# A softmax-attention layer whose five engine programs are written out for all 16 elements instead of looping over pairs

## Chip, cores and metric

The kernel runs on one core of one Trainium2 chip. The metric is the device time of one execution in microseconds (us), lower is better. Before the change the median of three executions is 1973.63 us (1973.22 to 1978.65).

## What is computed

The reference is a two-layer model on 16 batch elements of 512 tokens with 256 channels, in float32. Layer 0 is the one that the change touches:

```python
mod = (_silu(L0_c) @ L0_wmod).reshape(16, 6, 1, -1)
h = _layernorm(x) * (1 + ca) + sa
q, k, v = (split_heads(h @ w.T) for w in (q_w, k_w, v_w))     # 16 heads of 16
scores = where(causal, q @ k.T * 16 ** -0.5, -inf)
x = x + ga * ((softmax(scores) @ v) @ o_w.T)
h = _layernorm(x) * (1 + cb) + sb
x = x + gb * (gelu(h @ W1) @ W2)                              # W1, W2 composed from top-32 low-rank parts
```

Layer 1 (linear attention and a linear map with a low-rank addition) follows and is left alone.

## The kernel before

The program has four stages one after the other: a setup (modulation vectors, composed FFN weights), the softmax attention of layer 0, its FFN, and layer 1. In the trace the attention runs from about 150 to about 965 us, the FFN to about 1350 us, layer 1 to the end.

One batch element is the unit of the attention stage. All five engines have a hand-written order for it: `body(b, par, half_b)`, eight head pairs `p` of five units `u`, 40 slots. In each slot TensorE (PE) computes a unit of plain scores (L766) for the row maxima, a unit of transposed scores (L781), and in some slots a piece of a neighbouring element's work: projections (L826, L835), output projection (L852), transposes (L237, L806, L810, L843), attention times values (L797). VectorE (DVE) takes the maxima of the plain scores (L675). The maxima are transposed by PE (L806), copied by ScalarE (ACT) into `mrow` (L626), and sent by a small DMA that ACT itself issues (L630) into a row of `pack`; the transposed scores need that row. ACT takes the exponentials (L583), GpSimd (POOL) masks the diagonal blocks (L560). SyncE (SP) copies the split projections into `pack` by 12 transfers for each group of four heads (L468) and loads and stores the elements. The work of several elements overlaps: element b+1 is projected and element b-1 is finished while the scores of element b are computed. Elements are double buffered, so even and odd elements differ in the code (`par`).

The elements are driven by the helper `bodies`, each engine for itself. For n = 16 and `first=2`, bodies -1, 0 and 1 are written out, then one loop (`e.Fori`, L101) with two bodies in it runs (16 - 2 - 2) // 2 = 6 times, for elements 2 to 13, and bodies 14, 15 and 16 are written out:

```python
pairs = max(0, (n - first - ahead) // 2)
for b in range(-1, first):
    body(b, b % 2, b // 2)
if pairs:
    with e.Fori(0, pairs) as i:
        for b in (first, first + 1):
            body(i * 2 + b, b % 2, i + b // 2)
for b in range(first + 2 * pairs, n + 1):
    body(b, b % 2, b // 2)
```

In the loop the element's number is in a register, so a wait on a semaphore compares with a value that is computed first: by ALU_OP and FUSED_REGOPS instructions of the engine's own sequencer, at L581 on ACT and L662 on DVE for instance. In a written-out body it compares with a constant. The FFN calls `bodies` too, with its own default of `first=2`, and layer 1 has a helper of its own with a loop at L87.

Of the kernel before, what the change touches and what calls it, by code (L numbers as in the profile page):

```python
# [46 lines left out]
def since(e, sem, n):  # L47

    if not isinstance(n, int) or n > 0:
        e.wait_ge(sem, n)  # L50
# [42 lines left out]
def bodies(e, n, body, ahead=2, first=2):  # L93
# [14 lines that stand above are left out]
def valid(b, n):  # L108
    return not isinstance(b, int) or 0 <= b < n
# [193 lines left out]
def softmax_and_ffn_phase(nc, m, n, x_in, x_mid, x_out, weights, norm, gates, gates1, consts, late, summed, sums_stored,  # L303
# [106 lines left out]
    def exps_done(e, b, unit):  # L410

        for i in range(2):
            since(e, s[f"exp{i}_done"], 20 * b + (unit + 2 - i) // 2)

    def pair_of(b, p):

        return (b, p - 2) if p >= 2 else (b - 1, p + 6)
# [5 lines left out]
    def head(p, gi):  # L423
        return 2 * p + gi

    def at_end(b, k):

        return isinstance(b, int) and b == k
# [16 lines left out]
    with nc.Block() as block:  # L445

        @block.sync
        def _(e):
            def store(b):
                e.wait_ge(s["x_done"], 2 * (b + 1))  # L450
                e.dma_start(x_mid[b], xres).then_inc(s["stored"], 16)

            def fill(bt, G):
                c = G // 2

                since(e, s["st_ready"], 40 * (bt - 1) + 10 * G + 10)
                e.sem_inc(s["filling"], 1)
                if isinstance(bt, int) and bt == 0:
                    e.wait_ge(s["pads_set"], 2 * (G + 1))
                e.wait_ge(s["qk_lo_done"], 4 * bt + 2 * c + 2)  # L460
                for i in range(HEADS4):
                    hd, hh = head(2 * G + i % 2, i // 2), HEADS4 * (G % 2) + i
                    src = split[HD * hh:HD * hh + HD, :, c, :].bitcast(F32)
                    for r, qv, kv in ((0, QH, KH), (1, QH, KL), (2, QL, KH)):
                        at = ROWS * (i % 2) + HD * r
                        dst = pack[at:at + HD, :, hd, :].bitcast(F32)
                        planes = slice(qv, kv + 1, kv - qv)
                        e.dma_start(dst, src[:, planes]).then_inc(s[f"packed{G}"], 16)  # L468

            def body(b, par, half_b):  # L470
                if valid(b + 2, n):
                    norm.load(e, b + 2)
                if at_end(b, n - 2):
                    e.wait_ge(s["stored"], 16)
                    e.wait_ge(norm.s["normed"], T * n)
                    ffn.norm.load(e, 0)
                if at_end(b, n - 1):
                    e.wait_ge(s["qk_ready"], 4 * n)
                    ffn.load_sums(e, 0)
                for p in range(8):  # L480
                    if p == 5 and at_end(b, n - 1):
                        e.wait_ge(s["pv_ready"], 4 * (n - 1))
                        ffn.load_sums(e, 1)
                    if p == 3 and at_end(b, n):

                        e.wait_ge(s["st_ready"], 40 * n)
                        e.wait_ge(s["stored"], 16 * 2)
                        ffn.res.load(e, 0, 0, 0)
                        ffn.res.load(e, 1, 1, 0)
                    if p == 1 and valid(b - 2, n):  # L490
                        store(b - 2)
                    if p == 2 and valid(b - 1, n):
                        if isinstance(b, int) and b == 1:
                            e.wait_ge(sums_stored, 32)
                        since(e, s["stored"], 16 * (b - 1))
                        e.dma_start(xres, x_in[b - 1]).then_inc(s["xres_loaded"], 16)

                        since(e, s["gated_done"], 2 * (b - 1))
                        e.dma_start(gate[:], gates[ds(b - 1, 1), :].to_broadcast([P, D])).then_inc(s["gate_loaded"], 16)
                    if p % 2 == 0:  # L500
                        bt, G = (b + 1, p // 2 - 2) if p >= 4 else (b, p // 2 + 2)
                        if valid(bt, n):
                            fill(bt, G)

            bodies(e, n, body, first=2)
            store(n - 1)
            ffn.sync(e)

        @block.gpsimd
        def _(e):  # L510
            def pads(G):
                heads = slice(HEADS4 * G, HEADS4 * G + HEADS4)
                e.memset(pack[0:MAX_ROW, :, heads, :].bitcast(F32), 0.0).then_inc(s["pads_set"], 1)
                e.wait_ge(s["pads_set"], 2 * G + 1)
                e.memset(pack[MAX_ROW:P, 1, heads, :].bitcast(F32), 1.0).then_inc(s["pads_set"], 1)
                e.wait_ge(s["pads_set"], 2 * G + 2)

            e.memset(neg_mask[:], 0.0).then_inc(s["ones_set"], 1)
            e.wait_ge(s["ones_set"], 1)
            e.affine_select(out=neg_mask[:, S - P:S], in_=neg_mask[:, S - P:S], compare_op=ALU.is_ge, fill=NEG,  # L520
                            base=0, pattern=[[-1, P]], channel_multiplier=1).then_inc(s["ones_set"], 1)
            e.wait_ge(s["ones_set"], 2)
            e.memset(mcol[:], 0.0).then_inc(s["ones_set"], 1)
            e.wait_ge(s["ones_set"], 3)
            for G in range(2):
                pads(G)

            def rest():
                for G in range(2, 4):
                    pads(G)  # L530
                for i in range(2):
                    e.memset(vaug[i][:, :, :, HD:32], 1.0).then_inc(s["ones_set"], 1)
                    e.wait_ge(s["ones_set"], i + 4)

            def add(b, i):
                e.wait_ge(s["gated_done"], 2 * b + i + 1)
                half = xres[:, 2 * i:2 * i + 2, :]
                e.tensor_tensor(half, half, gated[:, 2 * i:2 * i + 2, :], ALU.add).then_inc(s["x_done"], 1)

            def body(b, par, half_b):  # L540
                if isinstance(b, int) and b == 0:
                    rest()
                for p in range(8):
                    if p == 5 and valid(b + 2, n):
                        norm.rsqrt(e, b + 2)
                    if p == 5 and at_end(b, n - 2):
                        ffn.norm.rsqrt(e, 0)
                    bp, q = pair_of(b, p)
                    if valid(bp, n):

                        rows = pT[q // 2 % 2][:, q % 2, :]
                        for i, part in enumerate((rows[:, 0:2048].rearrange("p (a x) -> p a x", a=4)[:, :, 0:P],
                                                  rows[:, 0:2048].rearrange("p (a x) -> p a x", a=2)[:, :, 640:640 + P],
                                                  rows[:, 2048:2560].rearrange("p (a x) -> p a x", a=2)[:, :, 0:P])):
                            if i != 1:

                                exps_done(e, bp, 5 * q + (3 if i == 0 else 4))

                                e.sem_inc(s["masking"], 1)
                            e.affine_select(out=part, in_=part, pattern=[[0, part.shape[1]], [1, P]],  # L560
                                            compare_op=ALU.is_ge, fill=0.0, base=0,
                                            channel_multiplier=-1).then_inc(s["masked"], 1)
                    if p == 1 and valid(b - 2, n):
                        add(b - 2, 1)
                    if p == 7 and valid(b - 1, n):
                        e.wait_ge(s["xres_loaded"], 16 * b)
                        add(b - 1, 0)

            bodies(e, n, body, first=2)
            add(n - 1, 1)  # L570
            ffn.gpsimd(e)

        @block.scalar
        def _(e):
# [76 lines left out]
                                since(e, s["o_ready"], 2 * bb)  # L651
                                e.activation(aT[0][:, part, :], bank[:], ACT.Copy).then_inc(s["aT_hi_done"], 1)

            bodies(e, n, body, first=2)
            ffn.scalar(e)

        @block.vector
        def _(e):
# [85 lines left out]
                                            gate[:].rearrange("p (o d) -> p o d", o=1).to_broadcast([P, 2, D]),  # L744
                                            ALU.mult).then_inc(s["gated_done"], 1)

            bodies(e, n, body, first=2)
            ffn.vector(e)

        @block.tensor  # L750
        def _(e):
# [134 lines left out]
                                e.wait_ge(s["max_done"], 40 * n)  # L886
                                ffn.down_tile(e, 0, 0, 0)

            bodies(e, n, body, first=2)
            ffn.tensor(e)  # L890


# [1128 lines left out]
```

## Time and profile before

| | us |
|---|---|
| median of three executions | 1973.63 (1973.22 to 1978.65) |
| profiled execution, its device time | 1977.43 |
| span of the profile in it | 1975.6 |
| PE busy | 1870.4 (95%) |
| PE weight loads busy | 1514.4 (77%) |
| DVE busy | 1397.6 (71%) |
| ACT busy | 1067.3 (54%) |
| POOL busy | 545.0 (28%) |
| attention stage, first score matmul of element 0 to that of the last unit of element 15 | 149.6 to 963.5 |

The profile is one execution. Busy time is the union of an engine's instructions in a stretch; PE and PEld are matmuls and weight loads of the same engine and overlap. "Idle before" names what released the engine; "issue" means that it waited for nothing that the profile shows. PEclk is the share of TensorE's full clock that was granted. Instructions of a sequencer alone (waits, register arithmetic, branches) count as no busy time and carry a q behind the engine's name.

### The profile page before, as it was taken

The page shows a single profiled execution, that of the slowest core. Times are in us where ns is not written, and L with a number is a line of the kernel's source. Part 1 is how long each engine was busy: PE and PEld are TensorE (multiplying, and loading weights), DVE is VectorE, ACT ScalarE, POOL GpSimd, SP SyncE. Part 2 cuts the span into 40 slices and gives each one's busy share as a digit, 9 for nine tenths or more (in the row PEclk, how much of TensorE's full clock was granted, in tenths as well). Part 3 has the DMA queues.
Part 4 walks back from the last instruction along what each step waited for, and adds up shares of the span by engine and source line. Part 5 has one row for each costly group of instructions (what it writes and reads, how often), then busy time and mean ns, then how long its engine had stood idle before and what let it go on. Part 6 is the DMA issues. An engine that isn't in the chain of part 4 may idle for free. (4 is left out here: it accounts for less than half of the span.)

```text
span 1975.6 us, 50062 instructions
## 1 busy us (share of the span) xinstructions
PE 1870.4 (95%) x16538; PEld 1514.4 (77%) x16538; DVE 1397.6 (71%) x4193; ACT 1067.3 (54%) x2005; POOL 545.0 (28%) x802
## 2 busy tenths in 40 slices
PE   7988999999999999999899999996999999999995
PEld 5876677677777677776589999995788888888885
DVE  5547788788878787888566666665576767767663
ACT  3534666666666666666533333332566656566662
POOL 0033222222222222223212111112133343433423
PEclk9997999999999999999999999998999999999998
DMA  8955454454544444455231111101211111110101
GB/s 216 239 137 90 91 100 98 95 98 98 99 95 97 95 98 95 97 101 109 76 129 43 53 53 42 42 22 51 68 41 56 36 69 35 57 46 35 58 26 46
DMA packets 72434, 159.61 MB, mean 81 GB/s; under 512 B 17918, under 2 KB 25559, under 8 KB 71767
## 3 DMA queue, kind: packets, MB, share of 16 engines
q1 hardware_dynamic: 70230, 157.35, 33.4%
q8 instruction: 57, 0.93, 0.2%
q10 hardware_dynamic: 2048, 0.53, 0.1%
q14 instruction: 99, 0.80, 0.1%
HBM read 79.62 MB, written 27.33 MB: 54 GB/s over the span
## 5 line engine op out<-in xcount | busy, mean ns | idle before, releaser
L675 DVE CUSTOM_DVE_ANT_0 soft_nat<-soft_nat,soft_neg_mask 128x512 f32<-128x512 f32 (+3 forms) x1024 | 480.3, 515 | 123.4 <-PE soft_nat L766 105.5
L583 ACT ACTIVATE soft_pT<-soft_st 128x512 f32<-128x512 f32 x640 | 375.2, 600 | 295.2 <-PE soft_st L781 282.1
L560 POOL TENSOR_SCALAR_AFFINE_SELECT soft_pT<-soft_pT 128x256 f32<-128x256 f32 (+1 forms) x384 | 177.7, 484 | 581.8 <-ACT soft_pT L583 543.9
L781 PE MATMUL soft_st<-soft_pack 97*128 97x512 f32 (+3 forms) x1024 | 295.9, 351 | 20.2 <-DMA soft_pack<-soft_mrow 9.6
L766 PE MATMUL soft_nat<-soft_pack 96*128 96x512 f32 (+3 forms) x1024 | 284.5, 340 | 9.1 <-DVE soft_mcol L675 4.8
L766 PEld LDWEIGHTS soft_nat<-soft_pack 96*128 96x128 f32 x1024 | 178.0, 194 | 63.3 <-issue 32.5
L781 PEld LDWEIGHTS soft_st<-soft_pack 97*128 97x128 f32 x1024 | 166.1, 191 | 56.2 <-ACT soft_pT L583 29.3
L1795 ACT ACTIVATE soft_g<-soft_st 128x512 f32<-128x512 f32 x128 | 76.3, 597 | 214.3 <-PE soft_st L1816 214.0
L797 PE MATMUL soft_pv<-soft_pT,soft_vaug 128*32 128x512 f32 (+3 forms) x2048 | 169.8, 450 | 1.5 <-ACT soft_oT L598 1.5
L675 DVE DVE_READ_ACCUMULATOR2_ANT soft_mcol<- 128x1 f32 x1024 | 145.4, 142 | 0.0
L1108 POOL TENSOR_SCALAR_AFFINE_SELECT lin_pT<-lin_pT 128x512 f32<-128x512 f32 x128 | 79.0, 638 | 238.4 <-ACT lin_pT L1134 238.2
L797 PEld LDWEIGHTS soft_pv<-soft_pT,soft_vaug 128*32 128x32 f32 x2048 | 54.6, 111 | 103.3 <-issue 97.6
L1802 DVE CAST soft_ffn_g_hi<-soft_g 128x512 fp32r<-128x512 f32 x128 | 58.3, 456 | 103.1 <-ACT soft_g L1795 103.0
L1245 DVE TENSOR_TENSOR lin_pT<-lin_st,lin_tri 128x512 f32<-128x512 f32 x128 | 82.0, 682 | 49.2 <-PE lin_st L1334 49.2
L1834 PE MATMUL soft_nat<-soft_ffn_w_hi,soft_ffn_g_hi 128*128 128x256 f32 x384 | 108.3, 282 | 1.2 <-DVE soft_ffn_w_lo L1787 1.2
L1834 PE MATMUL soft_nat<-soft_ffn_w_hi,soft_ffn_g_lo 128*128 128x256 f32 x384 | 108.4, 282 | 0.0
L1834 PE MATMUL soft_nat<-soft_ffn_w_lo,soft_ffn_g_hi 128*128 128x256 f32 x384 | 108.3, 282 | 0.0
L1804 DVE TENSOR_TENSOR soft_ffn_g_lo<-soft_g,soft_ffn_g_hi 128x512 fp32r<-128x512 f32 x128 | 103.2, 806 | 4.4
L1134 ACT ACTIVATE lin_pT<-lin_st 128x512 f32<-128x512 f32 x128 | 69.7, 599 | 42.2 <-PE lin_st L1334 42.1
L1139 ACT ACTIVATE lin_oT<-lin_pv 128x512 f32<-128x512 f32 x64 | 37.9, 592 | 97.8 <-PE lin_pv L1369 97.8
L217 POOL TENSOR_TENSOR soft_ffn_ln_rstd<-soft_ffn_ln_veps,top_minus_half 128x4 f32<-128x4 f32 x16 | 18.5, 1158 | 230.1 <-DVE soft_ffn_ln_veps L213 230.1
L1834 PEld LDWEIGHTS soft_nat<-soft_ffn_w_hi,soft_ffn_g_hi 128*128 128x128 f32 x384 | 72.9, 190 | 6.8 <-issue 1.4
(260 smaller groups left out, 4504.2 us busy)
## 6 DMA issues: line engine op xcount, KB each, us to landing
soft_pack<-soft_split SPq DMA_DIRECT2D x768, 64.0 KB, 2.4
set_raw<-in_ab SPq DMA_DIRECT2D x64, 320.0 KB, 15.0
top_ln_x<-x_after SPq DMA_DIRECT2D x17, 512.0 KB, 4.1
top_ln_x<-in_x SPq DMA_DIRECT2D x16, 512.0 KB, 3.6
soft_late<-in_x SPq DMA_DIRECT2D x16, 512.0 KB, 3.9
x_after<-soft_late SPq DMA_DIRECT2D x16, 512.0 KB, 2.9
soft_ffn_x<-x_after SPq DMA_DIRECT2D x16, 512.0 KB, 4.0
x_after<-soft_ffn_x SPq DMA_DIRECT2D x16, 512.0 KB, 2.9
```

Of the source, the lines that this page charges most:

```text
L560: e.affine_select(out=part, in_=part, pattern=[[0, part.shape[1]], [1, P]], compare_op=ALU.is_ge, fill=0.0, base=0, channel_multiplier=-1) ...
L583: e.activation(dst, bank[:], ACT.Exp, scale=float(HD) ** -0.5).then_inc(s[f"exp{i}_done"], 1)
L675: mm = e.tensor_tensor_reduce(bank[:, at:at + keys], bank[:, at:at + keys], neg_mask[:, S - keys:S], 1.0, LOWEST, ALU.add, ALU.max, cols[: ...
L766: mm = e.matmul(bank[:, at:at + keys], pack[0:MAX_ROW, 0, hd, P * t:P * t + P], pack[0:MAX_ROW, 1, hd, 0:keys], start=(i == 0), stop=True, ...
L781: mm = e.matmul(bank[:, at:at + S - P * t], pack[0:rows, 1, hd, P * t:P * t + P], pack[0:rows, 0, hd, P * t:S], start=True, stop=True, ski ...
L797: mm = e.matmul(pv[32 * hd:32 * hd + 32, P * j:S], vaug[par][:, j, 4 * G + hd, :], pT[G % 2][:, sl, at:at + S - P * j], start=(j == 0), st ...
L1108: e.affine_select(out=rows, in_=rows, pattern=[[0, T], [1, P]], compare_op=ALU.is_ge, fill=0.0, base=0, channel_multiplier=-1).then_inc(s[ ...
L1134: e.activation(pT[part % 2][:, i, :], st[i][:], ACT.Copy).then_inc(s["copied_act"], 1)
L1245: e.tensor_tensor(pT[part % 2][:, i, :].rearrange("p (t x) -> p t x", t=T), st[i][:].rearrange("p (t x) -> p t x", t=T), tri[:].rearrange( ...
L1795: e.activation(self.g32[:, j % 2, :], self.up[j % 2][:], ACT.Gelu_apprx_tanh).then_inc(s["gelu_done"], 1)
L1804: e.tensor_tensor(g[1][:, r, :], self.g32[:, j % 2, :], g[0][:, r, :].bitcast(F32), ALU.subtract).then_inc(s["g_lo_done"], 1)
L1834: mm = e.matmul(bank[:, t % 2 * D:(t % 2 + 1) * D], self.g[z][:, j % self.RING, t * P:(t + 1) * P], self.w[1][a][:, j, :], start=(i == 0 a ...
```

## The change

All five calls in the attention stage pass `first=n` in place of `first=2`. The number of loop passes becomes max(0, (16 - 16 - 2) // 2) = 0, so no loop is made, and bodies -1 to 15 come from the first `for` and body 16 from the last. The order of the work, the tiles, the transfers and the waits of each body stay as they are; only their operands are constants.

```diff
@@ block.sync, @@ -502
-            bodies(e, n, body, first=2)
+            bodies(e, n, body, first=n)
@@ block.gpsimd, @@ -566
-            bodies(e, n, body, first=2)
+            bodies(e, n, body, first=n)
@@ block.scalar, @@ -651
-            bodies(e, n, body, first=2)
+            bodies(e, n, body, first=n)
@@ block.vector, @@ -744
-            bodies(e, n, body, first=2)
+            bodies(e, n, body, first=n)
@@ block.tensor, @@ -886
-            bodies(e, n, body, first=2)
+            bodies(e, n, body, first=n)
```

## Rows read from the trace of the kernel before

**Rows 1.** The page, part 1: busy us, share of the span, instructions.

```profile
PE 1870.4 (95%) x16538; PEld 1514.4 (77%) x16538; DVE 1397.6 (71%) x4193; ACT 1067.3 (54%) x2005; POOL 545.0 (28%) x802
```

**Rows 2.** Line L766 alone, the plain scores: min/median/max ns, first and last start.

```profile
L766 PE MATMUL soft_nat<-soft_pack x1024: 218/340/793, 149.6 to 963.5; 96*128 96x512 f32 x43, 96*128 96x256 f32 x43, 96*128 96x384 f32 x43, 96*128 96x128 f32 x42
```

**Rows 3.** Busy time by stretch: elements 1, 2, 3, 4, 5, 6, 8 and 14.

```profile
core 0: us, PE busy (x) PEld busy (x) DVE busy (x) ACT busy (x) POOL busy (x), PEclk, DMA share, GB/s
...
201.40:253.30 51.90, 49.72 (x371) 36.22 (x370) 41.35 (x161) 32.95 (x67) 13.21 (x28) 1.00 0.47 86
253.30:302.90 49.60, 49.33 (x370) 36.23 (x369) 41.30 (x158) 32.49 (x66) 14.66 (x29) 1.00 0.51 100
302.90:352.50 49.60, 49.27 (x370) 36.29 (x369) 41.31 (x158) 32.45 (x66) 14.84 (x29) 1.00 0.51 100
352.50:405.70 53.20, 51.26 (x371) 36.82 (x370) 41.57 (x158) 32.25 (x66) 14.84 (x29) 0.97 0.47 93
405.70:455.80 50.10, 49.39 (x370) 36.23 (x369) 41.40 (x158) 32.50 (x66) 14.69 (x29) 1.00 0.51 98
455.80:507.30 51.50, 49.64 (x371) 36.42 (x370) 41.44 (x158) 32.50 (x66) 14.85 (x29) 1.00 0.49 96
...
557.20:609.80 52.60, 50.95 (x371) 36.79 (x370) 41.62 (x158) 32.36 (x66) 14.78 (x29) 0.97 0.47 94
...
864.50:914.10 49.60, 49.40 (x371) 36.26 (x369) 41.33 (x158) 32.51 (x66) 14.87 (x29) 1.00 0.53 108
```

**Rows 4.** The same view: elements 4 to 13 together, loop passes 2 to 6.

```profile
352.50:864.50 512.00, 501.08 (x3682) 365.15 (x3681) 414.51 (x1580) 324.47 (x660) 147.88 (x281) 0.99 0.49 96
```

**Rows 5.** Who waited for whom in element 4: us in total, times, longest.

```profile
DVE soft_nat L675 <- issue: 2.2, 1, 2.2
...
ACT soft_pT L583 <- issue: 2.2, 1, 2.2
PE soft_st L781 <- ACT soft_pT L583: 1.5, 1, 1.5
```

**Rows 6.** Instructions in order of time at the start of element 4: start, us.

```profile
355.53 0.60 ACT L583 ACTIVATE soft_pT<-soft_st 128x512 f32<-128x512 f32 x1 [2.20 <-issue]
...
356.18 0.79 PE L781 MATMUL soft_st<-soft_pack 97*128 97x512 f32 x1 [1.52 <-ACT soft_pT L583]
```

**Rows 7.** Busy time and granted clock just behind the start of elements 4, 6.

```profile
356.00:359.50 3.50, 3.32 (x19) 1.06 (x19) 3.15 (x10) 2.36 (x6) 0.00 (x0) 0.53 0.64 110
...
459.30:462.80 3.50, 3.24 (x29) 2.18 (x30) 3.10 (x9) 2.66 (x7) 0.00 (x0) 1.00 0.65 112
```

**Rows 8.** DMA queues in elements 2 and 3 (253.3 to 352.5): packets, MB.

```profile
q8 instruction: 6, 0.10, 0.4%
...
q14 instruction: 9, 0.07, 0.2%
```

**Rows 9.** DMA queues in elements 4 to 13 (352.5 to 862).

```profile
q1 hardware_dynamic: 28796, 48.53, 48.8%
q10 hardware_dynamic: 1264, 0.33, 0.3%
q14 instruction: 55, 0.45, 0.3%
```

**Rows 10.** Line L101, PE's loop branch, in attention and FFN: ns min/median/max.

```profile
L101 PEldq COMPARE_BRANCH  x12: 76/208/231, 350.8 to 1308.8; - x12
```

**Rows 11.** Line L581, ACT's register arithmetic ahead of its waits.

```profile
L581 ACTq ALU_OP  x462: 35/35/44, 254.0 to 862.7; - x154
```

**Rows 12.** Waits in element 14 (864.5 to 914.1).

```profile
PEld soft_pv L797 <- issue: 6.1, 23, 0.3
```

**Rows 13.** Waits in element 3 (302.9 to 352.5).

```profile
PEld soft_pv L797 <- issue: 6.0, 23, 0.3
```

**Rows 14.** Waits in element 1 (201.4 to 253.3).

```profile
PE soft_st L781 <- DMA soft_pack<-soft_mrow: 2.1, 5, 0.7
```

**Rows 15.** Waits in element 5 (405.7 to 455.8).

```profile
PE soft_st L781 <- DMA soft_pack<-soft_mrow: 0.5, 1, 0.5
```

## The prediction, made before the changed kernel was built or run

> **What bounds the kernel now.** I read the busy shares first: PE is busy for 95% of the span, the next engine, DVE, for 71% [rows 1]. The chain that ended last covers only the last 20 us of layer 1, so it says nothing of the attention stage, and I went by stretches instead. The plain scores of L766 are 64 matmuls for each element, 1024 in all [rows 2], so the start of every 64th is where PE begins a new element, and the differences are the element times. Busy time cut at these points gives one row per element [rows 3]. The reader should see three things. In an ordinary element (2, 3 and 14) PE is busy 49.3 to 49.4 us of 49.6, so PE alone sets the pace, and no other engine matters unless it stops PE. Elements 4, 6 and 8 took 53.2, 51.5 and 52.6 us for the same number of instructions; elements 10 and 12 repeat this with 52.7 and 52.6. Elements 5, 7, 9, 11 and 13 are near the ordinary time again, 49.7 to 50.1 us.
>
> The pattern follows the loop. Elements 2 and 3 are its first pass, which is entered by running on into it; 4, 6, 8, 10 and 12 are the first elements of passes 2 to 6, which are entered by the branch back. Element 14 is written out, and leaving the loop costs it nothing. So the trace of before holds the experiment already: the same body run straight on, and run behind a branch back.
>
> **What happens at the branch back.** In element 4 ACT once waited 2.2 us and DVE once 2.2 us for nothing that the profile shows, and PE once 1.5 us for ACT [rows 5]. In order of time: ACT had nothing to run until 355.53, and the transposed scores that needed the bank freed by ACT started at 356.18, 1.52 us late [rows 6]. The other four passes repeat it, with ACT's idle stretch between 2.1 and 2.3 us. What ACT and DVE wait for I read from the instruction queues. In the first pass, 99 us, q8 brought 6 packets and q14 brought 9 [rows 8]. In passes 2 to 6 no q8 packet came at all, while q14 went on with 55, that is 11 for each pass [rows 9]. One instruction stream is thus kept for the whole loop, and others are fetched anew in each pass; since the 6 large packets of q8 go with the longest stream, PE's, it is PE that does not stop by itself at the branch, and ACT and DVE that do.
>
> The stall has a second price. In the 3.5 us behind it, at element 4, the granted clock is 0.53, nearly the lower of TensorE's two levels (1.2 against 2.4 GHz), where at element 6 it stays 1.00 [rows 7]. Accordingly PE's busy time is 51.26 us in element 4 and 49.64 in element 6, against 49.27 in element 3 [rows 3]. So element 4 lost 3.6 us: 1.6 of added PE idle time (1.94 less 0.33) and 2.0 of slower matmuls; element 6 lost 1.9 us, 1.5 and 0.4.
>
> **The change, part by part.**
>
> The five branches back with their fetches. Elements 4, 6, 8, 10 and 12 took 53.2 + 51.5 + 52.6 + 52.7 + 52.6 = 262.6 us. Five ordinary elements are 5 x 49.6 = 248.0. Saved: 14.6 us, all of it on PE's path, since PE is what sets the time of this stage. What is late next is PE itself: it has 0.2 to 0.3 us of idle time left in an ordinary element.
>
> The elements behind them. All of elements 4 to 13 took 512.0 us [rows 4], so the five odd ones took 249.4, which is 1.4 us over 248.0. Part of it is a wait for the small transfer of the maxima: 0.5 us in element 5 [rows 15]. Whether it goes depends on how those transfers fall among the others, so the bounds are 0 and 1.4 us; nearest to it is element 3, the odd element of the one pass that was not stalled, which has none of it. As the collision with other transfers may come back, I take half: 0.7 us.
>
> The register arithmetic. ACT ran 462 of these instructions at L581, 35 ns each, in the 12 elements of the loop [rows 11]: 38 x 35 ns = 1.3 us of its sequencer in each element, and DVE and PE have such instructions too. None is on the path: element 3, with them, took 49.6 us and element 14, without, took 49.6. PE's own issue-bound place, the weight loads of L797, idled 6.0 us with them [rows 13] and 6.1 without [rows 12]. ACT's cover is its wait for the next transposed scores; were that gone, ACT would be at 32.5 + 1.3 us of 49.6, still far from PE. So 0, with bounds of 0 and, from the rounding of the element times, 0.1 us for each of 12 elements: 1.2 us.
>
> The branches themselves. PE's took 208 ns in the median [rows 10] but lie within the 14.6 us already.
>
> The longer code. Fetching in a straight line is what passes for elements 1, 2, 3 and 14 now: 6 packets of q8 and 9 of q14 in two elements [rows 8] with no loss in elements 2 and 3. Ten more elements make some 30 packets of q8 more, and fewer of q14 than the 55 now; beside 48.5 MB on q1 [rows 9] this is nothing. I take 0; the bound against it is the rival of fetches below. SP's fills and loads have the same order; SP waits for other engines, so its shorter instructions only let it wait earlier. The three transfers with the element's number in their address cost SP less arithmetic, off the path.
>
> The FFN and layer 1 have their own loops, which stay, and start earlier by what the attention saves.
>
> Sum: 14.6 + 0.7 + 0 = 15.3 us. Against the profiled execution that gives 1977.4 - 15.3 = 1962.1. That execution lies 3.8 us above the median of the three; nothing in the sum depends on why, so the same difference is taken from the median: 1973.6 - 15.3 = **1958.3 us**.
>
> **A rule beside the rows.** The rows say that a branch back costs 1.9 to 3.6 us. The Trainium skill, Advanced Engine Details and Errata, section Control Flow Timing, puts a compare-and-branch at about 108 ns. By that figure alone five branches would be an estimated 0.5 us, and the change would not be measurable. The Trainium skill, Runtime: NRT & Kernel Launch, section Instruction fetch mechanics, says that a taken branch whose target has left the small instruction buffer must fetch it by DMA first. By that rule the stall goes with the loop; the trace agrees with it in the 11 packets of each pass.
>
> **The rivals.**
>
> Only the branch is saved. If the 2.2 us stalls came from something else that returns every second element, such as the burst of fills at an element's start, five PE branches of 0.21 us would go: 1.0 us, 1972.6. Against it: element 14 starts like element 4, and elements 2 and 14 have no such stall. Chance 0.03. The skill's branch time, named above, points to this one.
>
> The stall goes but the slow stretches don't. The clock fell behind four of the five stalls. If it falls now and then in a long attention stage whatever the loop does, only the idle part is saved, 5 x 1.6 = 8.0 us: 1965.6. Against it: in elements 1, 2, 3 and 14 the clock reads 1.00 throughout. Chance 0.10.
>
> Fetches show up in the straight line. The written-out code is many times longer than any buffer; if in ten elements one fetch each came as late as at a branch back, and cost PE 1.5 us, 15 us would be given back: about 1973. Against it: the view of waits puts no idle stretch of ACT or DVE over 0.45 us down to issue in any written-out element, nor in 2 and 3. Chance 0.05.
>
> Slower: the maxima's transfers collide. Element 1, written out, took 51.9 us at full clock, and 2.1 us of it is PE waiting for the small transfer from `mrow` [rows 14]. If the element's shorter instructions moved ACT's transfers and SP's fills into that relation, and it held, ten elements at 51.9 would be 519 us against 512.0: 7 us slower, 1980.6. The change turns slower once the mean element exceeds 51.2 us. Against it: elements 2 and 3 recover from it with the same order of work, and element 14 took 49.6 us. Chance 0.04.
>
> The change doesn't do what it says. The loop count works out to 0, so this has no weight of its own. The register arithmetic may matter where I see no place for it, giving 1950 to 1954: chance 0.03.
>
> **How the numbers follow.** The forecast has 0.75. Its own range is 15.3 less the 0.7 and 2 us of scatter, plus 0.7, 1.2 and 2 us: 1954.5 to 1961. The range with 8 in 10 takes in the second rival too: 1954.5 to 1966.0. It leaves out the branch alone, the fetches, the collisions and the large gain, 0.15 together, and a little of the forecast's own tail. A measurement of this kernel can tell about 0.3% from no change, 5.9 us. Faster by more than that: 0.75 + 0.10 + 0.03 = 0.88. Within it: 0.03 + 0.05 = 0.08. Slower: 0.04.
>
> **What the changed profile would show.** Right: 16 element times with 4 to 13 all at 49.5 to 49.9 us; no wait of over 1 us put down to issue on ACT or DVE; granted clock 1.00 in each; about 3 packets of q8 in every element where there were none; no L101 before the FFN. The term of 0.7 is right if the odd elements sum to about 248.7. Wrong: even elements still above 51 us (the branch was not the cause), a clock below 1.00 with no stall before it (second rival), short stalls in odd places with an instruction packet landing at their end (fetches), or waits for `mrow` in every element (collisions).

## The result: 5 us in place of 15

| | before | after |
|---|---|---|
| median (17 executions each) | 1976.4 us | 1971.1 us |
| profiled execution, span | 1975.6 us | 1968.1 us |
| elements 4 to 13 | 512.0 us | 505.2 us |
| elements 2 to 14, 13 of them | 660.8 us | 656.3 us |

The ratio is 0.9977 with a 95% interval of 0.9968 to 0.9985. The changed kernel is faster, but by 5.3 us (0.27%), where 15.3 were forecast, and 1971.1 lies outside the range of 1954.5 to 1966.0.

The page of the changed kernel, part 1, answers to [rows 1]:

```profile
PE 1860.8 (95%) x16538; PEld 1508.4 (77%) x16538; DVE 1395.7 (71%) x4193; ACT 1070.5 (54%) x2005; POOL 546.3 (28%) x802
```

Busy time by stretch of the changed kernel, cut at the same places as [rows 3]: elements 2, 4, 5, 9 and 13, then elements 4 to 13 together, then 2 to 14.

```profile
250.20:300.60 50.40, 49.46 (x370) 36.27 (x369) 41.29 (x158) 32.62 (x66) 14.81 (x29) 1.00 0.50 98
...
351.40:402.50 51.10, 49.63 (x370) 36.27 (x369) 41.39 (x158) 32.66 (x66) 14.81 (x29) 1.00 0.49 97
402.50:451.90 49.40, 49.38 (x370) 36.36 (x369) 41.30 (x158) 32.54 (x66) 14.88 (x29) 1.00 0.50 100
...
601.90:653.70 51.80, 49.76 (x370) 36.26 (x369) 41.39 (x158) 32.82 (x66) 14.87 (x29) 1.00 0.49 96
...
805.40:856.60 51.20, 49.55 (x371) 36.26 (x370) 41.31 (x158) 32.72 (x66) 14.81 (x29) 1.00 0.49 97
...
351.40:856.60 505.20, 495.41 (x3683) 362.91 (x3682) 413.61 (x1580) 326.39 (x660) 148.38 (x281) 1.00 0.50 98
250.20:906.50 656.30, 644.46 (x4786) 471.70 (x4785) 537.58 (x2054) 424.28 (x858) 192.90 (x365) 1.00 0.50 99
```

What the loop cost is gone: no element of 53 us, and a granted clock of 1.00 in each of elements 1 to 14, where [rows 3] had 0.97 behind a stall. But only elements 5 and 8 are at the ordinary 49.4 us. The others are 0.3 to 2.2 us above 49.6, and elements 2 and 3, whose code was run straight on before as well, went from 49.6 and 49.6 to 50.4 and 50.8. Element 0 is written out in both kernels and went from 51.8 to 49.5 us; in the kernels below it is 48.2 to 51.1 us, so this is taken for scatter and not for an effect of the change. The view of waits says what for. First the kernel before, elements 2 to 14:

```profile
ACT soft_pT L583 <- issue: 10.9, 5, 2.3
DVE soft_nat L675 <- issue: 10.9, 5, 2.3
PE soft_st L781 <- ACT soft_pT L583: 7.6, 5, 1.6
...
PE soft_st L781 <- DMA soft_pack<-soft_mrow: 1.5, 6, 0.5
```

The same view of the changed kernel, elements 2 to 14:

```profile
PE soft_st L781 <- DMA soft_pack<-soft_mrow: 10.8, 16, 1.6
DVE soft_nat L675 <- issue: 0.4, 1, 0.4
```

The five waits for ACT are gone, and 16 waits for the row of maxima stand in their place. 656.3 less 13 ordinary elements (644.8) is 11.5 us. These waits are 10.8 of the 11.8 us in which PE is idle there (656.30 less 644.46); an ordinary element has 0.2 to 0.3 us of idle time too, and PE's busy time has grown by about 3 us over 13 x 49.33.

The DMA view of each kernel gives the instruction packets and the store of a finished element (L451), in us to landing, the last number. The kernel before, elements 2 to 14:

```profile
q14 instruction: 67, 0.55, 0.2%
q8 instruction: 9, 0.15, 0.1%
x_after<-soft_late SPq DMA_DIRECT2D x13, 512.0 KB, 2.6
```

The changed kernel, the same elements:

```profile
q8 instruction: 39, 0.64, 0.4%
...
q14 instruction: 41, 0.34, 0.2%
...
x_after<-soft_late SPq DMA_DIRECT2D x13, 512.0 KB, 4.4
```

TensorE's stream needs three packets of 16 KB in each element (39 packets, 0.64 MB). TensorE's instructions in an element are 368 matmuls, 368 weight loads and 33 to 35 waits, 769 to 771. For 13 elements that is about 10,010 instructions in 39 packets, so some 257 instructions, and 64 bytes for each, go with one packet: an element is a nearly whole number of packets, and they come at nearly the same places in each, at about 15, 29 and 48 us. The first meets the store, which SP issues 14.2 us into the element (up to 15.1). It does so in 12 of the 13 elements. In element 11 it came at 12.5 us, before the store, and there the store took 2.6 us. The DMA view of the four microseconds around it in element 2 (264 to 268) shows both:

```profile
q8 instruction: 1, 0.02, 2.4%
...
x_after<-soft_late SPq DMA_DIRECT2D x1, 512.0 KB, 4.4
```

### The profile page after: what moved, and what is told of

It reads as the page before. It is cut to its first block and busy times, and to the rows that moved or that the text cites. A ratio compares the mean times of both kernels' runs of the same rounds, so it can differ in the third digit from the quotient of the medians.

```text
span 1968.1 us, 47225 instructions
## 1 busy us (share of the span) xinstructions
PE 1860.8 (95%) x16538; PEld 1508.4 (77%) x16538; DVE 1395.7 (71%) x4193; ACT 1070.5 (54%) x2005; POOL 546.3 (28%) x802
## 5 line engine op out<-in xcount | busy, mean ns | idle before, releaser
L766 PE MATMUL soft_nat<-soft_pack 96*128 96x512 f32 (+3 forms) x1024 | 283.2, 338 | 8.9 <-DMA soft_pack<-soft_split 4.7
L766 PEld LDWEIGHTS soft_nat<-soft_pack 96*128 96x128 f32 x1024 | 176.8, 192 | 61.8 <-issue 31.4
L797 PE MATMUL soft_pv<-soft_pT,soft_vaug 128*32 128x512 f32 (+3 forms) x2048 | 165.4, 441 | 1.5 <-ACT soft_oT L598 1.5
L217 POOL TENSOR_TENSOR soft_ffn_ln_rstd<-soft_ffn_ln_veps,top_minus_half 128x4 f32<-128x4 f32 x16 | 18.5, 1158 | 229.9 <-DVE soft_ffn_ln_veps L213 229.9
## 6 DMA issues: line engine op xcount, KB each, us to landing
set_raw<-in_ab SPq DMA_DIRECT2D x64, 320.0 KB, 15.8
top_ln_x<-x_after SPq DMA_DIRECT2D x17, 512.0 KB, 3.9
top_ln_x<-in_x SPq DMA_DIRECT2D x16, 512.0 KB, 4.1
soft_late<-in_x SPq DMA_DIRECT2D x16, 512.0 KB, 3.9
x_after<-soft_late SPq DMA_DIRECT2D x16, 512.0 KB, 4.3
soft_ffn_x<-x_after SPq DMA_DIRECT2D x16, 512.0 KB, 4.2
x_after<-soft_ffn_x SPq DMA_DIRECT2D x16, 512.0 KB, 2.9
```

What stands on the lines that cost most here:

```text
L766: mm = e.matmul(bank[:, at:at + keys], pack[0:MAX_ROW, 0, hd, P * t:P * t + P], pack[0:MAX_ROW, 1, hd, 0:keys], start=(i == 0), stop=True, ...
L797: mm = e.matmul(pv[32 * hd:32 * hd + 32, P * j:S], vaug[par][:, j, 4 * G + hd, :], pT[G % 2][:, sl, at:at + S - P * j], start=(j == 0), st ...
```

## The experiments

Each ran beside the kernel before. "Fetch" stands for the transfer of an instruction packet, "row" for the small transfer of the maxima by L630. The eight rows of an element start at about 4, 9, 16, 20, 28, 34, 40 and 47 us.

**Which stream does the harm.** Four kernels with only some of the five programs written out.

```diff
 # a_pe_loops: the changed kernel, but in block.tensor
-            bodies(e, n, body, first=n)
+            bodies(e, n, body, first=2)
```

> TensorE keeps its loop over pairs of elements, the other four engines are written out. The written-out kernel lost 11.0 us in elements 2 to 14 to TensorE waiting for the row of maxima, where the kernel before lost 2.1 us. Theory F (instruction packets get in the way of the row's transfer, whichever engine they are for): the large packets of q8, three in each element, are gone, those of q14 stay; of the 13 long waits three or four stand beside a q8 packet, so the waits fall to about 7 or 8 us and the time to about 1968. Theory S (the q8 packet at 15 us into each element delays the store, and with it the load of the next residual, into the fourth row): the waits at 24 to 25 us into an element, 4.8 us, go as well, about 1965 or below. Theory T (only the shorter sequencer work moves the transfers against each other, fetches don't matter): as written out, 1971.

Measured: 1960.3 us, ratio 0.9919 (0.9903 to 0.9935) to the kernel before at 1975.6. That is 15.3 us, the very sum of the prediction, more than theory F gave and within the "1965 or below" of theory S. The exact agreement is partly luck: in the profiles elements 4 to 13 gained 15.0 us, elements 2 and 3, which still have their q8 packets, lost 2.3 (51.1 and 50.4 us for 49.6 and 49.6), and element 0 gained 2.1 in its scatter. Its elements 2 to 14:

```profile
250.50:898.70 648.20, 642.44 (x4787) 472.87 (x4785) 537.66 (x2054) 423.12 (x858) 192.97 (x365) 1.00 0.50 99
...
PE soft_st L781 <- DMA soft_pack<-soft_mrow: 4.1, 8, 0.9
...
x_after<-soft_late SPq DMA_DIRECT2D x13, 512.0 KB, 2.6
```

With TensorE's loop kept, the q8 packets of elements 4 to 13 are gone, the store is quick again, and the waits for rows fall from 10.8 to 4.1 us.

```diff
 # c_act_dve: the kernel before, but in block.scalar and block.vector
-            bodies(e, n, body, first=2)
+            bodies(e, n, body, first=n)
```

> Only ScalarE and VectorE are written out; TensorE, GpSimd and SyncE loop. The stalls at the branch back go with these two alone (all theories). Theory F: like the kernel in which only TensorE loops, about 1968, a little less if SyncE's and GpSimd's own instruction packets had done harm. If SyncE's written-out form (its loads and the gate's transfer in another form) shifts the transfers onto the row, this kernel is clearly faster than that one: near the 1961 that the prediction would give from this day's median of before.

Measured: 1959.8 us, 0.9920 (0.9905 to 0.9936). Within 0.6 us it is the same as with SyncE and GpSimd written out too, so their form costs and brings nothing that can be measured.

```diff
 # b_only_pe: the kernel before, but in block.tensor
-            bodies(e, n, body, first=2)
+            bodies(e, n, body, first=n)
```

> Only TensorE is written out, the other four keep the loop. Theory F and S: the stalls at the five branches back stay, for they are ScalarE's and VectorE's, and the q8 packets come on top: the time is that of the kernel before or up to 5 us above, 1976 to 1981. Theory T: TensorE's missing arithmetic changes nothing, as before. If the branch back of TensorE had been part of the stalls: 5 us below before.

Measured: 1980.2 us, 1.0023 (1.0009 to 1.0037), slower than before. The five stalls are all there, 7.9 us of TensorE's time behind ACT, and the store takes 3.8 us in the median. TensorE's written-out code is a loss by itself.

```diff
 # l_act_only: the kernel before, but in block.scalar
-            bodies(e, n, body, first=2)
+            bodies(e, n, body, first=n)
```

> Only ScalarE is written out, the other four loop. The prediction put the stall at each branch back down to ScalarE and VectorE both, each idle for 2.1 to 2.3 us. If either alone holds TensorE as long, because the scores' banks wait for VectorE's maxima as the transposed scores' banks wait for ScalarE, nearly all of the stall stays: 1972 to 1976. If TensorE waits for ScalarE alone, as the row of the trace says, the gain is near the full 15 us: 1961.

Measured: 1969.4 us, 0.9962 (0.9948 to 0.9975): 7.2 us, between the two. VectorE keeps its stalls, and in elements 2 to 14 TensorE now waits for it:

```profile
PE soft_nat L766 <- DVE soft_mcol L675: 5.2, 10, 1.0
```

Taking away ScalarE's stall alone, the one that ended TensorE's wait in [rows 5], is not enough; behind it VectorE's was next, 0.7 to 1.0 us for each pass and 0.2 more a little later. VectorE alone written out was not run.

**Where the packets fall.** The same work, with increments of a semaphore that nobody waits for ahead of TensorE's program, so that its block boundaries lie elsewhere.

```diff
 # g_pad64, g_pad128, g_pad192: the changed kernel, in block.tensor of the attention
+            for _ in range(64):   # 128, 192
+                e.sem_inc(s["padding"], 1)
             bodies(e, n, body, first=n)
```

> All written out, and 64 increments of an unused semaphore at the start of TensorE's attention program, so that the boundaries of its instruction blocks, and with them the q8 packets, come about 4 us earlier in every element (near 11, 26 and 44 us in place of 15, 30 and 48). Theory S (the packet at 15 us delays the store that starts at 14.2, hence the next load, hence the fourth row): the store lands in 2.6 us again, the waits at 24 us go, and 4 to 5 us come back: about 1966. Theory F (any instruction packet near a row): a change of a few us either way. Theory W (it is not the fetches but TensorE's written-out waits that set the engines' relation otherwise): the time stays at 1971, and the waits stay where they are in the elements.

> The same with 128 increments: the packets come about 8 us earlier in every element, near 7, 22 and 40 us. Theory S: none at the store any more, but one close to the landing of the fourth row (issued at 20.3, landed at 22 to 23): the store is quick, the fourth row slow; between 1966 and 1971. Theory F: as bad as the unpadded kernel or worse where a packet meets a row in each element, 1971 to 1975. Theory W: 1971, waits in the same places.

> The same with 192 increments: the packets come about 12.5 us earlier in every element, near 2.5, 17 and 36 us. Theory S: the packet at 17 us meets the end of the store and the load's start, so about 1970. Theory F: another set of rows is met (those issued at 3.9, 16.0 and 33.6), 1966 to 1975. Theory W: 1971, waits in the same places.

Measured: 1970.8 us (ratio 0.9979, 0.9970 to 0.9989), 1982.3 (1.0033, 1.0021 to 1.0045) and 1988.9 (1.0071, 1.0056 to 1.0086). These times can't be read alone: element 0 began at 160.6, 169.6 and 179.2 us in place of 148.9, since an increment there costs 0.16 to 0.18 us of the path. Elements 2 to 14 are what tells: 654.0, 650.3 and 650.5 us in place of 656.3, and the first, profiled in an execution 9 us above its median, holds one wait of 3.0 us in element 14 (56.2 us) that the others don't have. In all three the store took 2.6 us in the median. The packets of the first were at about 10, 27 and 43 us. The times as a whole were missed, for the padding's own cost had been left out.

The three answer the theories as well. Theory W falls, since the waits moved with the packets. Theory F is nearly gone too: with 128 increments a q8 packet started at 20 to 22 us in eleven of the 13 elements, beside the fourth row issued at about 20.3, and only two waits followed at 24 to 25.5 us, 0.9 and 0.4 us. Beside the row issued at about 40 us the packets did some harm, four waits of 0.3 to 0.9 us at 43 to 44 us. All its waits for rows are 5.8 us, against 10.8 in the changed kernel.

```diff
 # n_pad56_setup: the changed kernel, in block.tensor of the setup, where TensorE waits 9.1 us for VectorE
+            for _ in range(56):
+                e.sem_inc(s["padding"], 1)
             e.wait_ge(s["ones_set"], 1)
             e.wait_ge(s["weights_done"], 3)
```

> All written out, and 56 increments of an unused semaphore at the start of TensorE's program in the setup, where it waits 9.1 us for VectorE, so that they should cost little. From there on the boundaries of TensorE's instruction blocks lie 56 instructions earlier: the q8 packet that met the store 15 us into each element should come near 11 us. In the three padded kernels the padding cost 11.7, 20.7 and 30.3 us before element 0, and without that they would have come out at 1959 to 1962. Theory S: the store lands in 2.6 us, elements 2 to 14 take 647 to 650 us in place of 656, and the time is 1960 to 1965, with not one useful instruction changed against the changed kernel at 1971.1. If the padding mattered otherwise (a delay of TensorE against the other engines at the start of the attention), it stays at 1971.

Measured: 1960.8 us, ratio 0.9926 (0.9905 to 0.9946) to 1976.6. Not one useful instruction is changed or moved against the changed kernel at 1971.1, and 10 us are back. Stretch, waits and DMAs of its elements 2 to 14:

```profile
249.30:896.50 647.20, 642.27 (x4786) 471.65 (x4785) 537.42 (x2054) 422.76 (x858) 192.31 (x365) 1.00 0.51 100
...
PE soft_st L781 <- DMA soft_pack<-soft_mrow: 3.4, 8, 0.9
...
q8 instruction: 39, 0.64, 0.4%
...
x_after<-soft_late SPq DMA_DIRECT2D x13, 512.0 KB, 2.6
```

The same 39 packets as in the changed kernel, and none of the harm. So it is not their number, nor the written-out waits, but where they fall. The increments move all three packets of an element, to about 10, 28 and 43 us (in element 2 the first came at 259.2 us, 9.9 us into it), but what went speaks for the first: of the 7.4 us of waits that are gone, 5.1 lay at 24 to 25.5 us and 1.9 at 18 to 19.5 us, all behind the store and none behind the packets at 29 and 48.

**How a late store reaches TensorE.** Behind the store SP waits for its landing, and then issues the load of the next residual (L496, 512 KB), the gate (L499) and 12 fills; the fourth row starts at 20.3 us among them. With the store at 2.6 us the load began at about 16.8 us of the element, with the store at 4.3 to 4.8 mostly at 18.5 to 19.1. The changed kernel's element 10, whose store took 3.9 us, in order of time:

```profile
671.80 0.34 SPq L496 DMA_DIRECT2D soft_late<-in_x  x1
...
672.19 0.43 SPq L499 DMA_DIRECT2D soft_gate<-gates  x1
...
672.74 8.45 SPq L468 DMA_DIRECT2D soft_pack<-soft_split  x13
674.00 0.63 ACTq L630 DMA_DIRECT2D soft_pack<-soft_mrow  x1
```

1.0 us of wait for this row followed at 24.7 us of the element. Elements 2, 4, 7, 12 and 13 have the same wait at the same place, 0.3 to 1.6 us; the six sum to 5.3 us, and element 9 has another 0.3. A late store does not always end in this wait: elements 3, 5 and 8 had stores of 4.3 to 4.6 us and no such wait, and in the kernel before the odd elements 5 to 13 had stores of 3.6 to 3.9 us and loads at 18.0 to 18.4 without it.

```diff
 # r_fill_first: the changed kernel, in block.sync
-                    if p == 2 and valid(b - 1, n):
-                        ...   # load of the residual and of the gate
                     if p % 2 == 0:
                         ...   # fill
+                    if p == 2 and valid(b - 1, n):
+                        ...   # load of the residual and of the gate
```

> The changed kernel with one step of SyncE's order turned round: the 12 fill transfers of the third pair come ahead of the load of the residual and the gate, so the load no longer starts right behind the store at 18.6 us and no longer runs beside the fourth row (issued at 20.3). If the late store acts through that load, the waits at 24 to 25 us of elements 2, 4, 7, 10, 12 and 13 go (5.3 us), and the time is 1964 to 1966 with the packets where they are. If the fills are enough to make the fourth row late, or the load now hits a later row, 1971 or above.

Measured: 1973.6 us, ratio 0.9981 (0.9966 to 0.9997) to 1976.4, no gain on the changed kernel. Its profile answers both halves. No wait at 24 to 25 us is left in any element. But the fills now start right behind the store, at 14.7 us, and the third row, issued at 16, runs among them: waits of 0.4 to 1.4 us at 18 to 20 us, in eleven of the twelve elements 3 to 14. In elements 6, 10 and 11, with waits of 1.1 to 1.4 us, the granted clock is 0.97, where the changed kernel had 1.00; that is a second cost of this order. In elements 2 to 14:

```profile
PE soft_st L781 <- DMA soft_pack<-soft_mrow: 11.6, 16, 1.4
```

The path from the store over the load to the fourth row is so shown in part: what ran beside that row made it late. That the other rows have a margin too small for a burst of transfers fits the waits of this run for the third row. How the changed kernel's own waits for the third row, 2.4 us at 18 to 19.5 us, come about stays open: that row is issued at 16 us, before the load.

**Giving the row a lead.**

```diff
 # d_mt_early: the changed kernel
-    SHARED = [... ("mt", 7, -1, 2), ("mt", 0, 0, 7), ("mt", 1, 0, 12), ... ("mt", 5, 0, 32), ("mt", 6, 0, 37) ...]
+    SHARED = [... ("mt", 7, -1, 1), ("mt", 0, 0, 6), ("mt", 1, 0, 11), ... ("mt", 5, 0, 31), ("mt", 6, 0, 36) ...]
```

> All five written out as in the changed kernel, and the transposes of the maxima one slot (about 1.2 us) earlier in each element, so that the row's transfer starts earlier. If what is lost is TensorE's wait for that transfer, waits of 0.8 to 1.0 us are covered and about 8 of the 11 us come back: about 1963. If the row only stands before another late thing (the fills, the exponentials), the waits change their name and the time stays at 1971. If VectorE has not finished the maxima by then, TensorE waits for VectorE in each of 8 pairs instead, and it is slower than 1971.

Measured: 1985.0 us, 1.0048 (1.0032 to 1.0063): slower. The waits for rows fell to 3.7 us, but two of the eight transposes came before VectorE was done, in each of 13 elements:

```profile
PE soft_gen L806 <- DVE soft_on L728: 15.2, 13, 1.2
PE soft_gen L806 <- DVE soft_aT_lo L734: 10.3, 13, 1.1
PE soft_st L781 <- DMA soft_pack<-soft_mrow: 3.7, 7, 0.9
```

So those two ("mt" 5 and 6) were left where they were, in four kernels.

```diff
 # k_rows_early: the changed kernel; j_pe_loops_rows_early: a_pe_loops; o_loop_rows_early: the kernel before;
 # q_pad56_rows_early: n_pad56_setup; each with
-    SHARED = [... ("mt", 7, -1, 2), ("mt", 0, 0, 7), ("mt", 1, 0, 12), ("mt", 2, 0, 17), ("mt", 3, 0, 22), ("mt", 4, 0, 27) ...]
+    SHARED = [... ("mt", 7, -1, 1), ("mt", 0, 0, 6), ("mt", 1, 0, 11), ("mt", 2, 0, 16), ("mt", 3, 0, 21), ("mt", 4, 0, 26) ...]
```

> TensorE loops, the others are written out (1960.3), and six of the eight transposes of the maxima come one slot earlier; those at slots 32 and 37 stay, as they waited 0.8 and 1.2 us for VectorE when they were moved. If the 4.2 us that TensorE still waits for rows in elements 2 to 14 are covered by the added lead of 1.2 us, 3 to 4 us come back: about 1957. If a transpose now waits for VectorE's maxima in every pair, it is slower than 1960. If the rows are late only because the transfers before them are, it is the same 1960.

Measured: 1948.8 us, ratio 0.9873 (0.9858 to 0.9889): 11.5 us below a_pe_loops, more than the 4 expected. Elements 2 to 14:

```profile
250.10:889.00 638.90, 636.94 (x4786) 474.02 (x4785) 536.85 (x2054) 426.64 (x858) 192.16 (x364) 1.00 0.51 101
...
PE soft_st L781 <- DMA soft_pack<-soft_mrow: 0.5, 2, 0.3
```

In these elements 9.3 us are gained. 3.6 us are waits for rows (4.1 to 0.5). Some 5.5 more come from TensorE's busy time, 642.4 to 636.9, 0.4 us for each element, by which even an undisturbed element is shorter (49.0 us). Why, these runs don't settle.

> All five written out as in the changed kernel, and six of the eight transposes of the maxima one slot earlier. Against the kernel in which TensorE loops and the rows are early (1948.8) it has the q8 packets at 15 us again. If a lead of 1.2 us hides what a late store does to the rows, it comes within 2 us of it, 1949 to 1951; if the packets harm in another way than through the rows, the 11 us between 1960.3 and 1971.1 are found again: about 1960.

Measured: 1960.2 us, 0.9910 (0.9893 to 0.9927). The lead brings 11 us here too, but the 11 us between looping and written-out TensorE are still there. In elements 2 to 14 the store takes 4.2 us again, and the waits for rows are 6.9 us, most of them for the fourth, at 24.3 us:

```profile
PE soft_st L781 <- DMA soft_pack<-soft_mrow: 6.9, 11, 1.0
```

> All written out, the rows early as in the kernel at 1960.2, and the 56 increments in the setup that move the q8 packet from 15 to 11 us. If the packet that meets the store is what keeps the rows late even with their lead, the 11 us come back: 1949 to 1951, the time of the kernel in which TensorE loops. If something else about TensorE's written-out code is slow when the rows are early, it stays near 1960.

Measured: 1947.4 us, 0.9857 (0.9838 to 0.9876), 1.6 us below the lower end of what was expected. Moving the packet off the store is worth 12.8 us with the rows early and 10.3 with them late. Of the kernels run it is the fastest, on a level with j_pe_loops_rows_early.

> The kernel before with its loops, and six of the eight transposes one slot earlier. If the two effects are separate, the 11.5 us that the earlier rows bring where TensorE alone loops come here too, and the branches back still cost their 15: about 1963 to 1964. If the earlier rows only pay where the branch stalls are gone, less.

Measured: 1970.7 us, 0.9957 (0.9938 to 0.9976). Only 5.9 us, where 12 had been expected. Before, the rows cost only 1.5 us, so there was little to win beside the 0.4 us per element; and the stalls are as before, with TensorE behind ACT for 7.2 us.

## Why the prediction was wrong

**The branches back, 14.6 us: right.** In the changed kernel's attention ACT and DVE are nowhere idle for issue above 0.4 us, the clock is 1.00 in each of elements 1 to 14, and where TensorE's code was left alone the gain was 15.3 and 15.8 us (a_pe_loops, c_act_dve). That TensorE does not stop by itself at the branch is borne out by the same kernels. The Trainium skill, Runtime: NRT & Kernel Launch, section Instruction fetch mechanics, says that a taken branch out of the buffer forces a fetch; by that rule the stalls were to go with the loops of ACT and DVE, and they did.

**The odd elements, 0.7 us: not separable** from the waits that replaced them; a_pe_loops has its elements 4 to 13 in 497.0 us, 15.0 below 512.0, so the two terms together were right for these ten elements, where TensorE fetches nothing.

**The register arithmetic, 0: right.** c_act_dve keeps it on three engines, a_pe_loops on one, and they agree within 0.6 us. n_pad56_setup, with none at all, is at the same 1960.8.

**The longer code, 0: wrong.** This is the step that failed, "beside 48.5 MB on q1 this is nothing". It cost 10.8 us (1971.1 against 1960.3; the gains over the kernel before are 5.3 and 15.3). Counting bytes was the wrong measure. The q8 packets, 0.9 to 1.9 us each, are 0.4% of the DMA engines' time, and the first of an element lengthened its store from 2.6 to 4.4 us in the median. The trace shows how in element 2: of the store's 128 packets of 4 KB 120 had ended 2.4 us behind its issue, when all of them had in n_pad56_setup, and the last eight ended one after another up to 3.9 us. In this schedule the store, the load behind it and the row for TensorE follow one another with little slack, so that in seven of the 13 elements TensorE then waited for the fourth row.

The evidence that straight-line code is harmless was elements 2 and 3 of the first pass; there an element is about 853 instructions of TensorE, with the register arithmetic, and the packets fell at 13.7 and 8.7 us, before the store's start at 14.5 and 14.2. In the written-out code 769 to 771 instructions hold them near 15 us in nearly every element. The prediction had the sign of it in view: stores of the odd elements took 3.5 to 3.9 us in the kernel before, with a q14 packet at 15.3 to 16.0 us. I did not look at the landing times of single transfers. The same section of the Trainium skill says that crossing a block boundary is mostly hidden; the trace agrees for TensorE itself, which has no matmul waiting for issue in elements 2 to 14, and disagrees for the kernel, which lost about 10 us through the transfers of other engines.

**The rivals.** "Slower: the maxima's transfers collide" had the right wait and the right place, at a chance of 0.04 and 51.9 us for each element; what came was 50.5 us, below the 51.2 from which it decides, so the change stayed a gain. It blamed the timing of ACT's and SP's issue, not the packets. The fetch rival looked for an engine that waits for its own instructions, and none does. The clock rival and "only the branch" fell. Two rivals had times near the measured one, 1972.6 (only the branch) and 1973 (fetches), by luck: 15 us gained and 10 lost happen to leave 5. The sign was right, and the size was a third of the forecast. One slip of the sum changes nothing: 1973.6 less 15.3 and 3.9 is 1954.4, not 1954.5.

## What to carry to other kernels

Writing the loop out paid here on the engines that fetched their code anew in each pass and that others waited for. It lost on TensorE, whose code stayed for the whole loop and needed no transfers from the second pass on; such an engine is better left in its loop. Where a large program runs straight on, look at when its instruction packets come: if a period of the work is close to a whole number of blocks, they can fall at the same place each time, and a few dead instructions in an idle stretch can move them off a transfer that others wait for. Judge an added transfer by what it runs beside and by the landing time of that one, not by its share of the bytes.

## What the runs showed of the hardware

The sixteen traces hold 208 stores of 512 KB in elements 2 to 14. Beside a store means here that the packet was still running 0.8 us behind the store's issue and had started by 2.4 us. The 112 stores with no instruction packet beside them took 2.6 us, three of them 2.7 to 2.8. The 36 with packets of 8 KB alone took 3.4 to 3.9 us, the 48 with one of 16 KB alone 3.5 to 4.8 us but for one of 3.1, whose packet started 0.1 us behind the issue, and the 12 with both kinds 3.5 to 4.8 us. An increment of a semaphore, alone as an instruction ahead of a busy TensorE stretch, cost 0.16 to 0.18 us: 64, 128 and 192 of them delayed element 0 by 11.7, 20.7 and 30.3 us. And ScalarE's stall and VectorE's stall at the same branch, each of 2.2 us, hid one another in part: taking away ScalarE's brought 7.2 us, both 15.8.
